# An own order for the first seven slots of a gated cross-attention and feed-forward kernel

## The chip, the cores and the metric

The kernel runs on one core of one Trainium2 chip. The metric is the device time of one execution in microseconds (us), the median of the runs of one job. The engines of the core have names of their own in the profile: PE is TensorE (matrix products and transposes, PEld its weight loads), DVE is VectorE, ACT is ScalarE, POOL is GpSimd, SP is SyncE, which here only starts DMAs (SPq, ACTq and so on are the queues of the engines). Each engine works through its own instructions in order, and they wait for one another on semaphores.

## The reference, cut to what matters

```python
def reference(x, ctx, g_xattn, g_ffn, Wq, Wk, Wv, w_gate, w_up, w_down):   # x, ctx: 64 x 64 x 256
    x = x + tanh(g_xattn) * xattn(layernorm(x), ctx)
    x = x + tanh(g_ffn) * ffn(layernorm(x))
    return x

def xattn(x, context):              # 32 heads of 8
    q, k_raw, v_raw = x @ Wq.T, context @ Wk.T, context @ Wv.T
    kv = concatenate([k_raw, v_raw], -1).reshape(b, m, 32, 8, 2)   # k and v interleaved
    q, k = rmsnorm(q), rmsnorm(k)   # per head: t * rsqrt(mean(t * t) + 1e-6)
    attn = softmax(einsum('bhnd,bhmd->bhnm', q, k) * 8 ** -0.5)
    return einsum('bhnm,bhmd->bhnd', attn, v)

def ffn(x):                         # 256 -> 1024 -> 256
    return (silu(x @ w_gate.T) * (x @ w_up.T)) @ w_down.T
```

## The kernel before

**Tiling.** 64 batch rows of 64 tokens are taken two at a time: 32 pairs of 128 tokens, one token per partition. Four pairs make a group, and the feed-forward part works on a whole group (512 tokens). Large products are made of three (`product`, L311): every operand is split into a high part and a rest (`_hi`, `_lo`), and hi x hi, hi x lo and lo x hi are added. So each weight has to be loaded into `stage`, copied to its high part on ScalarE and its rest taken on VectorE (`split_weights`, L471 and L592); there are eight pieces, two for q/k/v (`w_qkv`), four for gate and up (`w_up`), two for down (`w_down`).

**Slots.** The order is written by hand. `slots` (L94) calls each engine's `emit(s)` 40 times, once a slot; within slot s the engine works on several pairs of different age: `s.back(1)` is the pair before s, and so on. `run` (L101) leaves out pairs that don't exist. Slot s holds, for pair s, LayerNorm and the transposes of its x and context; for s-1 the projection, the RMS norm of q and k, and their split into two fp16 parts (`q4`, `kz`); for s-2 the scores and exponentials and half of attention; for s-3 the rest of attention, its division by the sums, the residual and the second LayerNorm; for s-4 the transposes of the normed tokens (`yT`). From slot 7 on each slot also has up to six feed-forward pieces (`FFN_PIECES`, L36): G and U are the gate and up product of one of eight hidden chunks, D is half of a down product of one pair. The slots before the first of these are called the fill here.

**The path of one pair.** LayerNorm statistics on VectorE (L602, L607), variance + eps and its power -1/2 on GpSimd (L786, L791), norm on VectorE (`xn`, L611), transposes on TensorE (L324, L327), `tT_hi` on ScalarE (L486), `tT_lo` on VectorE (L617), projection on TensorE: twelve products for q and k ("qk"), six for v. Squares on ScalarE (`sq`, L502), their sums (`ss`, L622), half means (L627) and a first guess of the inverse root (`rqk`, L633) on VectorE, then three Newton steps of four small instructions each on GpSimd (`newton`, L793 to L806: `nt`, `nt`, `nt`, `rqk`). VectorE multiplies (`qk_norm`, L639) and makes q's high and low fp16 part (L649, L654), ScalarE k's high part (`kz`, L515), GpSimd k's low part (L812). SP transposes q (`flip_q`, L273) and k (`flip_k`, two DMAs, L281) into `qT` and `kT`. Then 16 score products (L367), two exponentials (L482), 16 more and two more exponentials, attention (L382) in two halves, a copy (`oT`, L521), transposes back (L392), inverses (L659), normalising (L664), residual (`xr`, L671), the second LayerNorm (L676 to L685, L786 and L791 again), two transposes (L400), `yT_hi` (L506) and `yT_lo` (L691).

**Single buffers.** `rqk`, `half_ms`, `nt`, `qk32`, `q4`, `kz`, `qT`, `kT`, `tT_hi` and `tT_lo` hold one pair. `qk_norm` waits until the low part of the pair before is made, `k_high` until its `kT` has landed, `flip_q` until its scores are done. `filling(s)` (L117) is true for the first six pairs; in it the q/k products use two banks by turns. v's products and the input transposes share one bank (`v_ps`, L200), so the transposes wait until v is taken (`v_taken`, L321).

The two waits on which transposed data meets a single buffer:

```python
            def flip_q(s):
                wait(sp, S["s_done"], s.done(1, ROUNDS))
                sp.wait_ge(S["lo_q"], s.done())
```
```python
            def k_high(s):
                act.wait_ge(S["norm_done"], s.done())
                wait(act, S["kT_done"], s.done(1, 32))
```

## Time and profile before

| | |
|---|---|
| median of 3 runs | 511.33 us (510.01 to 511.89) |
| the profiled execution | 509.56 us |
| its span, first to last instruction | 507.7 us |
| TensorE busy | 466.9 us, 92% of the span |
| VectorE, GpSimd, ScalarE busy | 346.4, 303.0, 266.3 us (68%, 60%, 52%) |
| mean granted TensorE clock | 0.959 of full speed |

The profile names instructions by engine, line and operation, with the tile written and the tiles read (buffer numbers left out, and all PSUM banks called bank). A granted clock of 1.00 is TensorE's full 2.4 GHz, 0.50 is 1.2 GHz. Matrix products overlap in the pipeline, so a step of a chain is read from start to start. What bounds a kernel that fills slowly and then streams is not told by one percentage for the span; it is read stretch by stretch.

### The profile page before, as it was taken

The page shows a single profiled execution, that of the slowest core. Times are in us where ns is not written, and L with a number is a line of the kernel's source. Part 1 is how long each engine was busy: PE and PEld are TensorE (multiplying, and loading weights), DVE is VectorE, ACT ScalarE, POOL GpSimd, SP SyncE. Part 2 cuts the span into 40 slices and gives each one's busy share as a digit, 9 for nine tenths or more (in the row PEclk, how much of TensorE's full clock was granted, in tenths as well). Part 3 has the DMA queues.
Part 4 walks back from the last instruction along what each step waited for, and adds up shares of the span by engine and source line. Part 5 has one row for each costly group of instructions (what it writes and reads, how often), then busy time and mean ns, then how long its engine had stood idle before and what let it go on. Part 6 is the DMA issues. An engine that isn't in the chain of part 4 may idle for free.

```text
span 507.7 us, 13761 instructions
## 1 busy us (share of the span) xinstructions
PE 466.9 (92%) x5504; PEld 399.9 (79%) x5504; DVE 346.4 (68%) x783; ACT 266.3 (52%) x586; POOL 303.0 (60%) x649
## 2 busy tenths in 40 slices
PE   3364757999999999999999999999999999999997
PEld 3353656888988899888988898888988898879887
DVE  5657666588678876788578866788568866654441
ACT  3455555666356654665456644666456635651340
POOL 1555766577557774777567765677567765742340
PEclk9659688999999999999999999999999999999999
DMA  7267454445454335545463336544454444320101
GB/s 227 38 158 171 90 108 84 65 83 86 77 115 73 68 70 86 114 75 85 84 125 72 72 69 109 82 81 76 75 127 85 78 68 93 56 45 1 43 0 43
DMA packets 117135, 42.58 MB, mean 84 GB/s; under 512 B 102992, under 2 KB 116304, under 8 KB 117072
## 3 DMA queue, kind: packets, MB, share of 16 engines
q1 hardware_dynamic: 112800, 37.50, 40.0%
q10 hardware_dynamic: 4272, 4.20, 2.6%
q8 instruction: 44, 0.72, 0.6%
q14 instruction: 19, 0.16, 0.1%
HBM read 12.32 MB, written 4.19 MB: 33 GB/s over the span
## 4 chain that ended last, share of the span: by engine, by line
PE 83%; DVE 5%; POOL 3%; ACT 3%; issue 3%; DMA 2%; SPq 1%; POOLq 0%; DVEq 0%; ACTq 0%
PE bank L314 23%; PE bank L315 21%; PE bank L316 21%; PE bank L382 7%; PE bank L367 4%; PE bank L392 2%; PE bank L400 2%; PE bank L324 1%; PE bank L327 1%; DVE wup_lo L594 1%; DMA kT<-kz 1%; POOL nt L799 1%; POOL rqk L806 1%; POOL nt L801 1%; DMA stage<-w_qkv 1%
## 5 line engine op out<-in xcount | busy, mean ns | idle before, releaser
L821 POOL TENSOR_TENSOR h_lo<-hb,h_hi 128x512 fp32r<-128x512 f32 x64 | 82.7, 1292 | 56.1 <-ACT h_hi L536 55.4
L314 PE MATMUL bank<-yT_hi,wup_hi 128*128 128x512 f32 x256 | 105.4, 412 | 0.0
L315 PE MATMUL bank<-yT_lo,wup_hi 128*128 128x512 f32 x256 | 101.6, 397 | 0.0
L316 PE MATMUL bank<-yT_hi,wup_lo 128*128 128x512 f32 x256 | 101.3, 396 | 0.0
L812 POOL TENSOR_TENSOR kz<-qk,kz 128x256 f16<-128x256 f32 x64 | 48.7, 780 | 46.9 <-ACT kz L515 46.9
L314 PE MATMUL bank<-wdn_hi,h_hi 128*128 128x256 f32 x256 | 74.2, 290 | 0.1
L482 ACT ACTIVATE p<-bank 128x512 f32<-128x512 f32 x128 | 69.0, 594 | 7.2 <-PE bank L367 7.2
L316 PE MATMUL bank<-wdn_hi,h_lo 128*128 128x256 f32 x256 | 72.0, 281 | 0.0
L315 PE MATMUL bank<-wdn_lo,h_hi 128*128 128x256 f32 x256 | 71.9, 281 | 0.0
L536 ACT ACTIVATE h_hi<-hb 128x512 fp32r<-128x512 f32 x64 | 40.3, 629 | 52.8 <-DVE hb L715 52.8
L314 PE MATMUL bank<-wqkv_hi,tT_hi 128*128 128x256 f32 x192 | 61.3, 319 | 4.2 <-DVE tT_lo L617 4.2
L710 DVE SCALAR_TENSOR_TENSOR hb<-hb,bank 128x512 f32<-128x512 f32 x64 | 43.2, 676 | 28.2 <-ACT hb L532 28.1
L532 ACT ACTIVATE hb<-bank 128x512 f32<-128x512 f32 x64 | 38.0, 594 | 45.4 <-PE bank L316 45.3
L314 PEld LDWEIGHTS bank<-yT_hi,wup_hi 128*128 128x128 f32 x256 | 48.1, 188 | 12.0 <-issue 0.2
L316 PEld LDWEIGHTS bank<-yT_hi,wup_lo 128*128 128x128 f32 x256 | 48.3, 189 | 11.8
L315 PE MATMUL bank<-wqkv_lo,tT_hi 128*128 128x256 f32 x192 | 57.4, 299 | 0.0
L316 PE MATMUL bank<-wqkv_hi,tT_lo 128*128 128x256 f32 x192 | 57.3, 298 | 0.0
L315 PEld LDWEIGHTS bank<-yT_lo,wup_hi 128*128 128x128 f32 x256 | 48.3, 189 | 8.9
L715 DVE TENSOR_TENSOR hb<-hb,bank 128x512 f32<-128x512 f32 x64 | 43.9, 685 | 9.2 <-PE bank L316 3.9
L314 PEld LDWEIGHTS bank<-wdn_hi,h_hi 128*128 128x128 f32 x256 | 48.3, 189 | 1.9 <-DVE hb L710 0.5
L315 PEld LDWEIGHTS bank<-wdn_lo,h_hi 128*128 128x128 f32 x256 | 48.5, 189 | 0.0
L316 PEld LDWEIGHTS bank<-wdn_hi,h_lo 128*128 128x128 f32 x256 | 48.3, 189 | 0.0
(69 smaller groups left out, 934.6 us busy)
## 6 DMA issues: line engine op xcount, KB each, us to landing
xbuf<-x SPq DMA_DIRECT2D x32, 128.0 KB, 2.1
cbuf<-ctx_in SPq DMA_DIRECT2D x32, 128.0 KB, 2.2
out<-obuf ACTq DMA_DIRECT2D x7, 512.0 KB, 3.2
stage<-w_up SPq DMA_DIRECT2D x4, 512.0 KB, 4.7
kT<-kz SPq DMA_TRANSPOSE x64, 4.4
stage<-w_down SPq DMA_DIRECT2D x2, 512.0 KB, 5.2
stage<-w_qkv SPq DMA_DIRECT2D x2, 384.0 KB, 3.8
qT<-q SPq DMA_TRANSPOSE x32, 3.3
```

Source lines behind the costliest of these rows:

```text
L314: mm(o, lh, rh, start=first, stop=False)
L315: mm(o, lh, rl, start=False, stop=False)
L316: return mm(o, ll, rh, start=False, stop=last)
L367: last = mm(o[:, tt, b, :], kT[rows, b, g, :, :].rearrange("p a m -> p (a m)"), qT[rows, g, b, :], start=True, stop=True)
L382: last = mm(o_ps[32 * j:32 * j + 32, col:col + SEQ], vz[:, s.ring(2), t, b, :, :].rearrange("p a c -> p (a c)"), p32[:, r, u, tt * P + b * ...
L482: nc.scalar.activation(p32[:, r, u, :], s_ps[u][:, :], ACT.Exp, scale=SCALE).then_inc(S["p_done"], 1)
L532: nc.scalar.activation(hb[:, c % 3, :], ffn_bank(piece)[:, :], ACT.Tanh, scale=0.5).then_inc(S["tanh_done"], 1)
L536: nc.scalar.activation(h_hi[:, c, :], hb[:, c % 3, :], ACT.Copy).then_inc(S["h_hi_done"], 1)
L710: v.scalar_tensor_tensor(out=buf, in0=buf, scalar=1.0, in1=ffn_bank(piece)[:, :], op0=ALU.add, op1=ALU.mult).then_inc(S["gt_done"], 1)
L715: v.tensor_tensor(buf, buf, ffn_bank(piece)[:, :], ALU.mult).then_inc(S["h_done"], 1)
L812: last = g.tensor_tensor(kz_rows(1, a), k32(a), kz_rows(0, a), ALU.subtract)
L821: g.tensor_tensor(h_lo[:, c, :], hb[:, c % 3, :], h_hi[:, c, :].bitcast(F32), ALU.subtract).then_inc(S["h_lo_done"], 1)
```

## The change

- The first seven slots (`FILL_PAIRS` 6 to 7) get an order of their own, `emit_filling`, on TensorE, ScalarE, VectorE and GpSimd.
- In them the projection of pair s stands in slot s, right after its transposes, not in slot s+1, and so do its squares, sums, guess and first Newton step. The other two Newton steps stand in slot s+1.
- LayerNorm of the input is a slot ahead: slot s norms pair s+1. To allow it SP loads x and context two pairs ahead (`AHEAD`), and `xbuf` has eight places for four.
- One weight piece is split in each of the slots 0 to 5; before, two in each of the slots 1 to 3. SP's load of the next piece stands ahead of the slot's q and k transposes.
- In the fill, v is projected into a bank of the feed-forward part, so that the input transposes don't wait for its copy.
- VectorE: inverses and normalising stand ahead of the sums, the residual behind the guess; the second norm (`yn`) comes a slot later. ScalarE: the squares stand ahead of the exponentials and the split, the latter between the two pairs of exponentials.
- The zero fills of `vz` and `kz` stand ahead of the first LayerNorm and of the first weight split.
- For the first group the gate and up pieces are dealt 6, 6, 4 to the slots 7, 8, 9; before, 4, 6, 6. The first gate product thereby stands ahead of slot 7's transposes.

The core of the diff:

```diff
+FIRST_PIECES = [[], [(kind, c) for c in range(3) for kind in "GU"], [(kind, c) for c in range(3, 6) for kind in "GU"],
+                [(kind, c) for c in range(6, CH) for kind in "GU"]]
...
+    def pair(self):
+        return GROUP * self.grp + self.q
...
     def pieces(self):
+        if self.grp == 1:
+            return FIRST_PIECES[self.q] + [None] * (6 - len(FIRST_PIECES[self.q]))
...
-FILL_PAIRS = 6
+FILL_PAIRS = 7
+AHEAD = 2
...
-        xbuf = sb("xbuf", [P, 4, DIM])
+        xbuf = sb("xbuf", [P, 8, DIM])
...
-        v_ps = tr_ps[:, 0:DIM]
+        def v_ps(s):
+            return (ffn_ps[0] if filling(s) else tr_ps)[:, 0:DIM]
...
         def split_in_slot(s):
-            if s.grp > 0 or not 1 <= s.q <= 3:
-                return []
-            return [QKV_PIECES + 2 * s.q - 2, QKV_PIECES + 2 * s.q - 1]
+            i = QKV_PIECES + s.pair()
+            return [i] if i < len(pieces) else []
...
             def load_pair(s):
...
-                wait(sp, S["x1_done"], s.done(4))
-                sp.dma_start(xbuf[:, s.q, :], x_t[s.turn, pair, :, :]).then_inc(x_in[s.q], 16)
+                wait(sp, S["x1_done"], s.done(8))
+                wait(sp, S["tr_done"], s.done(4))
+                sp.dma_start(xbuf[:, s.ring(8), :], x_t[s.turn, pair, :, :]).then_inc(x_in[s.q], 16)
...
             def emit(s):
-                if s.grp > 0:
-                    run(load_pair, s)
+                if s.pair() + AHEAD >= GROUP:
+                    run(load_pair, s.back(-AHEAD))
+                if QKV_PIECES <= s.pair() < len(pieces) - 2:
+                    load_weights(s.pair() + 2)
...
-                if s.grp == 0 and s.q >= 2:
-                    load_weights(2 * s.q)
-                    load_weights(2 * s.q + 1)
...
             def transposes(s):
...
-                wait(pe, S["v_taken"], s.done(1))
+                if not filling(s.back(1)):
+                    wait(pe, S["v_taken"], s.done(1))
...
                 if part == "qk":
-                    wait(pe, S["norm_done"], s.done(2 if filling(s.back(1)) else 1))
+                    wait(pe, S["norm_done"], s.done(2 if filling(s) else 1))
...
                 else:
-                    one(v_ps, 1, 2 * DIM).then_inc(S["v_done"], 1)
+                    wait(pe, S["v_taken"], s.done(1))
+                    one(v_ps(s), 1, 2 * DIM).then_inc(S["v_done"], 1)
...
-                        pe.wait_ge(S["norm_done"], FILL_PAIRS)
...
+                if s.grp == 1 and n == 1:
+                    pe.wait_ge(S["norm_done"], FILL_PAIRS // 2 * 2)
+                if s.grp == 1 and n == 2:
+                    pe.wait_ge(S["v_taken"], FILL_PAIRS)
...
-            def emit(s):
-                run(project, s.back(1), "qk")
+            def emit_filling(s):
+                run(transposes, s)
...
-                run(project, s.back(1), "v")
+                run(project, s, "qk")
+                run(out_transposes, s.back(3))
+                run(scores, s.back(2), 0)
+                run(project, s, "v")
+                run(scores, s.back(2), 1)
+                run(attend, s.back(2), 0)
+            def emit(s):
+                if filling(s):
+                    emit_filling(s)
+                    return
+                if not filling(s.back(1)):
+                    run(project, s.back(1), "qk")
+                run(attend, s.back(3), 1)
+                run(y_transposes, s.back(4))
+                if not filling(s.back(1)):
+                    run(project, s.back(1), "v")
...
-                    heads = v_ps[SEQ * b:SEQ * (b + 1), :].rearrange("p (t a d) -> p t a d", a=2, d=HD)
+                    heads = v_ps(s)[SEQ * b:SEQ * (b + 1), :].rearrange("p (t a d) -> p t a d", a=2, d=HD)
...
+            def emit_filling(s):
+                if not is_first(s):
+                    run(t_hi, s)
+                run(take_oT, s.back(3))
+                run(y_hi, s.back(4))
+                run(take_v, s.back(1))
+                run(squares, s)
+                run(k_high, s.back(1))
+                run(exps, s.back(2), 0)
+                split_more(s)
+                run(exps, s.back(2), 1)
             def emit(s):
-                run(squares, s.back(1))
+                if filling(s):
+                    emit_filling(s)
+                    return
+                if not filling(s.back(1)):
+                    run(squares, s.back(1))
...
-                if not is_first(s):
-                    run(t_hi, s)
+                run(t_hi, s)
...
-                split_more(s)
...
+            v.memset(vz_flat[:, :], 0.0).then_inc(S["zeroed"], 1)
...
             def first_stats(s):
...
-                v.bn_stats(st1[:, :], xbuf[:, s.q, :]).then_inc(S["bn1"], 1)
+                v.bn_stats(st1[:, :], xbuf[:, s.ring(8), :]).then_inc(S["bn1"], 1)
...
             def first_norm(s):
...
-                v.tensor_scalar(xn[:, s.ring(2), :], xbuf[:, s.q, :], mv1[:, 0:1], rstd1[:, 0:1],
+                v.tensor_scalar(xn[:, s.ring(2), :], xbuf[:, s.ring(8), :], mv1[:, 0:1], rstd1[:, 0:1],
...
             def residual(s):
...
-                v.scalar_tensor_tensor(out=xr[:, s.ring(8), :], in0=asum[:, :], scalar=tgates[:, 0:1], in1=xbuf[:, s.q, :],
+                v.scalar_tensor_tensor(out=xr[:, s.ring(8), :], in0=asum[:, :], scalar=tgates[:, 0:1], in1=xbuf[:, s.ring(8), :],
...
-            def zero_and_halve_gate():
-                v.memset(vz_flat[:, :], 0.0).then_inc(S["zeroed"], 1)
+            def ones_and_zeros():
...
+            def halve_gate():
...
+            def emit_filling(s):
+                run(first_stats, s.back(-1))
+                run(first_mean, s.back(-1))
+                run(second_norm, s.back(4))
+                if not is_first(s):
+                    run(t_lo, s)
+                run(y_lo, s.back(4))
+                run(first_norm, s.back(-1))
+                run(qk_norm, s.back(1))
+                run(q_high, s.back(1))
+                run(q_low, s.back(1))
+                run(inverses, s.back(3))
+                run(normalize, s.back(3))
+                run(sums_of_squares, s)
+                run(half_means, s)
+                run(guess, s)
+                run(residual, s.back(3))
+                run(second_stats, s.back(3))
+                run(second_mean, s.back(3))
+                split_more(s)
             def emit(s):
-                if not is_first(s):
+                if filling(s):
+                    emit_filling(s)
+                    return
+                if filling(s.back(1)):
+                    run(second_norm, s.back(4))
+                else:
...
-                run(sums_of_squares, s.back(1))
-                run(half_means, s.back(1))
-                run(guess, s.back(1))
-                if not is_first(s):
+                    run(sums_of_squares, s.back(1))
+                    run(half_means, s.back(1))
+                    run(guess, s.back(1))
...
-                if not is_first(s):
-                    run(t_lo, s)
+                run(t_lo, s)
...
-                split_more(s)
...
+            ones_and_zeros()
...
-            zero_and_halve_gate()
+            halve_gate()
...
+            def emit_filling(s):
+                run(newton, s.back(1), 1)
+                run(variance, s.back(-1), mv1, ve1, "1")
+                run(rstd, s.back(-1), ve1, rstd1, "1")
+                run(newton, s.back(1), 2)
+                run(k_low, s.back(1))
+                run(newton, s, 0)
+                run(variance, s.back(3), mv2, ve2, "2")
+                run(rstd, s.back(3), ve2, rstd2, "2")
             def emit(s):
-                run(variance, s, mv1, ve1, "1")
-                run(rstd, s, ve1, rstd1, "1")
-                run(newton, s.back(1), 0)
+                if filling(s):
+                    emit_filling(s)
+                    return
+                if not filling(s.back(1)):
+                    run(variance, s, mv1, ve1, "1")
+                    run(rstd, s, ve1, rstd1, "1")
+                    run(newton, s.back(1), 0)
...
+            run(variance, FIRST, mv1, ve1, "1")
+            run(rstd, FIRST, ve1, rstd1, "1")
...
```

How rows move, first on VectorE from one pair's `qk` (norm) on, in the middle of the fill. Before:

```order
L639 TENSOR_TENSOR qk<-bank,rqk 128x512
L649 CAST q<-qk 128x64x8
L654 TENSOR_TENSOR q<-qk,q 128x64x8
L685 TENSOR_SCALAR yn<-xr,mv,rstd 128x256
L602 BN_STATS st<-xbuf 128x6
L606 MEMSET spare 128x1
L607 BN_AGGR mv<-st 128x2
L622 TENSOR_REDUCE ss<-sq 128x64
L627 TENSOR_SCALAR half_ms<-ss 128x64
L633 TENSOR_SCALAR rqk<-half_ms 128x64
L611 TENSOR_SCALAR xn<-xbuf,mv,rstd 128x256
L691 TENSOR_TENSOR yT_lo<-bank,yT_hi 128x2x128
```

Now:

```order
L687 TENSOR_TENSOR qk<-bank,rqk 128x512
L697 CAST q<-qk 128x64x8
L702 TENSOR_TENSOR q<-qk,q 128x64x8
L707 RECIPROCAL rinv<-bank 128x32
L712 TENSOR_TENSOR asum<-bank,rinv 128x256
L670 TENSOR_REDUCE ss<-sq 128x64
L675 TENSOR_SCALAR half_ms<-ss 128x64
L681 TENSOR_SCALAR rqk<-half_ms 128x64
L719 SCALAR_TENSOR_TENSOR xr<-asum,tgates,xbuf 128x256
L724 BN_STATS st<-xr 128x6
L728 MEMSET spare 128x1
L729 BN_AGGR mv<-st 128x2
```

The sums of the next pair follow q's two parts after the inverse and the normalising only; the residual, the split of a weight and the statistics come behind the guess (`rqk`).

On GpSimd between the low part of one k (`kz`) and that of the next, in the middle of the fill. Before, one pair's three Newton steps in a row:

```order
L812 TENSOR_TENSOR kz<-qk,kz 128x8x2x16 x2
L786 TENSOR_TENSOR ve<-mv,eps 128x1
L791 TENSOR_TENSOR rstd<-ve,neg_half 128x1
L799 TENSOR_TENSOR nt<-half_ms,rqk 128x64
L801 TENSOR_TENSOR nt<-nt,rqk 128x64
L803 TENSOR_TENSOR nt<-one_and_half,nt 128x64
L806 TENSOR_TENSOR rqk<-rqk,nt 128x64
L799 TENSOR_TENSOR nt<-half_ms,rqk 128x64
L801 TENSOR_TENSOR nt<-nt,rqk 128x64
L803 TENSOR_TENSOR nt<-one_and_half,nt 128x64
L806 TENSOR_TENSOR rqk<-rqk,nt 128x64
L799 TENSOR_TENSOR nt<-half_ms,rqk 128x64
```

Now the first step, two instructions for the second LayerNorm of an older pair, the second step, and two for the first LayerNorm of a younger one (the third step follows these):

```order
L886 TENSOR_TENSOR kz<-qk,kz 128x8x2x16 x2
L873 TENSOR_TENSOR nt<-half_ms,rqk 128x64
L875 TENSOR_TENSOR nt<-nt,rqk 128x64
L877 TENSOR_TENSOR nt<-one_and_half,nt 128x64
L880 TENSOR_TENSOR rqk<-rqk,nt 128x64
L860 TENSOR_TENSOR ve<-mv,eps 128x1
L865 TENSOR_TENSOR rstd<-ve,neg_half 128x1
L873 TENSOR_TENSOR nt<-half_ms,rqk 128x64
L875 TENSOR_TENSOR nt<-nt,rqk 128x64
L877 TENSOR_TENSOR nt<-one_and_half,nt 128x64
L880 TENSOR_TENSOR rqk<-rqk,nt 128x64
L860 TENSOR_TENSOR ve<-mv,eps 128x1
```

Both variance pairs of a slot stand between Newton steps; before, one stood ahead of them and one behind.

On TensorE at the first gate product. Before (the rows ahead are the last of pair 6's v projection):

```order
L316 MATMUL bank<-wqkv_hi,tT_lo 128x256
L392 MATMUL bank<-ident,oT 128x128 x4
L324 MATMUL bank<-ident,xn 128x128 x2
L327 MATMUL bank<-ident,cbuf 128x128 x2
L367 MATMUL bank<-qT,kT 128x64 x16
L314 MATMUL bank<-yT_hi,wup_hi 128x512
```

Now:

```order
L396 MATMUL bank<-p,vz 32x64 x32
L414 MATMUL bank<-ident,yn 128x128 x2
L326 MATMUL bank<-yT_hi,wup_hi 128x512
L327 MATMUL bank<-yT_lo,wup_hi 128x512
L328 MATMUL bank<-yT_hi,wup_lo 128x512
L326 MATMUL bank<-yT_hi,wup_hi 128x512
L327 MATMUL bank<-yT_lo,wup_hi 128x512
L328 MATMUL bank<-yT_hi,wup_lo 128x512
L406 MATMUL bank<-ident,oT 128x128 x4
L337 MATMUL bank<-ident,xn 128x128 x2
L340 MATMUL bank<-ident,cbuf 128x128 x2
L381 MATMUL bank<-qT,kT 128x64 x16
```

The first gate product follows the transposes of `yn` at once, and slot 7 has no projection ahead of it any more.

## Rows read from the trace of the kernel before

**Rows 1.** Windows: engines' busy time, PEclk is the granted clock; stretches of the span.
```profile
0.00:86.47 86.47, 49.07 (x682) 41.82 (x682) 55.20 (x129) 43.24 (x94) 46.25 (x129) 0.78 0.56 128
...
87.60:90.90 3.30, 3.30 (x53) 2.29 (x52) 2.26 (x6) 2.31 (x6) 2.20 (x4) 0.51 0.21 37
...
90.90:500.00 409.10, 408.43 (x4726) 350.12 (x4726) 287.23 (x645) 219.75 (x485) 254.24 (x516) 1.00 0.41 76
```

**Rows 2.** VectorE in order of time (start us, us, instruction): `qk` of pairs 0, 4, 5.
```profile
19.13 0.69 DVE L639 TENSOR_TENSOR qk<-bank,rqk 128x512 f32<-128x512 f32 x1 [2.39 <-POOL rqk L806]
...
65.27 0.69 DVE L639 TENSOR_TENSOR qk<-bank,rqk 128x512 f32<-128x512 f32 x1 [0.56 <-POOL rqk L806]
...
76.78 0.69 DVE L639 TENSOR_TENSOR qk<-bank,rqk 128x512 f32<-128x512 f32 x1 [1.09 <-POOL rqk L806]
```

**Rows 3.** In order of time, pair 5: projection, sum, Newton's first instruction.
```profile
67.14 0.58 PE L314 MATMUL bank<-wqkv_hi,tT_hi 128*128 128x256 f32 x1
...
70.74 0.69 DVE L622 TENSOR_REDUCE ss<-sq 128x64 f32<-128x512 f32 x1 [2.36 <-ACT sq L502]
...
71.97 0.42 POOL L799 TENSOR_TENSOR nt<-half_ms,rqk 128x64 f32<-128x64 f32 x1 [2.69 <-DVE rqk L633]
```

**Rows 4.** VectorE in order of time: q's low part, inverse, residual.
```profile
66.45 0.69 DVE L654 TENSOR_TENSOR q<-qk,q 128x512 f16<-128x512 f32 x1
...
72.45 0.35 DVE L659 RECIPROCAL rinv<-bank 128x32 f32<-128x32 f32 x1
...
73.30 0.53 DVE L671 SCALAR_TENSOR_TENSOR xr<-asum,tgates,xbuf 128x256 f32<-128x256 f32 x1
```

**Rows 5.** ScalarE and GpSimd in order of time: exponentials, k's parts, a variance pair.
```profile
65.02 1.09 ACT L482 ACTIVATE p<-bank 128x512 f32<-128x512 f32 x2 [1.59 <-PE bank L367]
...
65.99 0.72 ACT L515 ACTIVATE kz<-qk 128x256 f16<-128x256 f32 x2
...
66.80 1.56 POOL L812 TENSOR_TENSOR kz<-qk,kz 128x256 f16<-128x256 f32 x2 [0.78 <-ACT kz L515]
...
76.70 0.19 POOL L786 TENSOR_TENSOR ve<-mv,eps 128x1 f32<-128x1 f32 x1
...
76.97 0.55 POOL L791 TENSOR_TENSOR rstd<-ve,neg_half 128x1 f32<-128x1 f32 x1
```

**Rows 6.** SP's queue and TensorE: pair 5's transposes and first scores.
```profile
78.73 1.23 SPq L273 DMA_TRANSPOSE qT<-q  x1
...
80.01 3.47 SPq L281 DMA_TRANSPOSE kT<-kz  x2
...
86.13 0.41 PE L367 MATMUL bank<-qT,kT 64*128 64x64 f16 x16 [2.24 <-issue]
```

**Rows 7.** TensorE and VectorE at the start: pair 0's projection and sum.
```profile
8.77 0.55 PE L314 MATMUL bank<-wqkv_hi,tT_hi 128*128 128x256 f32 x1 [2.73 <-DVE tT_lo L617]
...
13.11 0.69 DVE L622 TENSOR_REDUCE ss<-sq 128x64 f32<-128x512 f32 x1
```

**Rows 8.** In order of time, the second norm to `yT`: VectorE, TensorE, ScalarE, VectorE.
```profile
78.57 0.76 DVE L685 TENSOR_SCALAR yn<-xr,mv,rstd 128x256 f32<-128x256 f32 x1
...
80.86 0.44 PE L400 MATMUL bank<-ident,yn 128*128 128x128 f32 x2
...
81.51 0.38 ACT L506 ACTIVATE yT_hi<-bank 128x256 fp32r<-128x256 f32 x1
...
82.15 0.42 DVE L691 TENSOR_TENSOR yT_lo<-bank,yT_hi 128x256 fp32r<-128x256 f32 x1
```

**Rows 9.** TensorE in the stream: from the out-transposes to the next gate product.
```profile
113.17 0.60 PE L392 MATMUL bank<-ident,oT 128*128 128x128 f32 x4
...
114.48 0.50 PE L314 MATMUL bank<-yT_hi,wup_hi 128*128 128x512 f32 x1
```

**Rows 10.** VectorE in order of time: two pairs of weight splits.
```profile
21.56 2.82 DVE L594 TENSOR_TENSOR wup_lo<-stage,wup_hi 128x1024 fp32r<-128x1024 f32 x2 [0.55 <-ACT wup_hi L473]
...
46.47 2.36 DVE L594 TENSOR_TENSOR wdn_lo<-stage,wdn_hi 128x1024 fp32r<-128x1024 f32 x2 [0.84 <-ACT wdn_hi L473]
```


## The prediction

> **What bounds the kernel now.** I read the windows first [rows 1]. From 90.9 us on TensorE is busy for 408.43 of 409.10 us at full clock: that stretch is a pure TensorE stream, and no reordering of other engines shortens it. Up to 86.47 us, where the first gate product (bank<-yT, wup) starts, TensorE is busy for only 49.07 us and idle for 37.4 us, at a mean granted clock of 0.78. So what the change can win lies in the fill, and it reaches the end only as an earlier start of the stream.
>
> The second view is the order of time in the fill. Call Qk the start of VectorE's normalising product (qk) of pair k. Q0 is 19.13, Q4 65.27, Q5 76.78 [rows 2]: 57.65 us for five slots, 11.5 us each. What sets it stands in [rows 3]: the q/k projection of pair 5 starts at 67.14, behind pair 3's attention; VectorE's sum follows 3.60 us later (12 products, then the squares), GpSimd's Newton steps start at 71.97, and Q5 comes at 76.78. Projection, sum and Newton stand in one row, and ahead of them is an attention whose transposed keys have to land first: pair 5's scores start at 86.13, Q5 + 9.35 [rows 6].
>
> **The change, part by part.** *Start.* The memsets leave the path. Pair 0's projection starts at 8.77, so its sum could start at 8.77 + 3.60 = 12.37; it starts at 13.11 [rows 3, 7]: 0.74 us won. But between pair 0's Newton steps now stands the variance and rstd of pair 2, 76.70 to 77.52 = 0.82 us in the row that I take for it [rows 5]. So Q0 stays at 19.2. Bounds: 0.8 us won, if that pair of instructions were hidden, to 0.1 lost.
>
> *Projection in the pair's own slot.* Behind pair k's scores now stands the projection of pair k + 3, not k + 2. That loop is 9.35 from Q to the scores, 3.60 from projection to sum, 1.23 and 4.81 for seeds and Newton [rows 2, 3], two variance pairs 1.64, and between scores and projection the exponentials, attention, transposes and the tT copies, for which I allow 4.5 us: 25.1 us for three slots, 8.4 us a slot. It drops below the next loop, and would stay below it at 10 us for the piece that I only allow for.
>
> *The new bound: one rqk buffer, VectorE and GpSimd in turn.* The seed of pair k + 1 may be written only after Qk has read rqk. From Qk it is 1.18 us to q's low part, 0.69 for that, 0.85 for inverse and normalise (rinv to xr), 1.23 from ss to the first nt: 3.95 us [rows 2 to 4]. Then Newton, 71.97 to 76.78, 4.81 us, with two variance pairs now between its steps, 1.64. Period **10.40 us**. GpSimd's low part of k ends at Qk + 3.09 (65.27 to 66.80 + 1.56) [rows 2, 5], ahead of 3.95, and hides. The split, now one a slot (2.36 us for two [rows 10]), stands on VectorE beside Newton: VectorE's list from seed to next qk comes to some 5.3 us by its durations, the split's 1.2 among them, and Newton with its pairs lasts 6.45. It hides with 1.1 us to spare, and past that each us costs one.
>
> Slots 1 and 2 have no inverse and one variance pair, and k's low part ends last there: 3.09 + 0.08 + 4.81 + 0.82 = 8.80. So Q1 = 28.0 and Q2 = 36.8.
>
> *The wait that comes next.* ScalarE's high part of k + 1 (kz) waits until the keys of k are transposed. Now the transpose of q issues at Q5 + 1.95 and that of k at Q5 + 3.23, 6.12 before the scores [rows 6]. In the new order the transpose of q, which waits for the second scores of the pair before, waits longer: those scores need exponentials that stand behind kz on ScalarE. That is 0.72 to kz, 0.72 for it, 1.09 for the exponentials [rows 5], 0.41 to 0.6 for the scores, 0.1 of hand-overs: Q + 3.1 to 3.2. Then 1.28 to the transpose of k and 6.12: keys at Q + 10.6. They are wanted at the next Q + 0.72 = Q + 11.1, half a microsecond of room. In slot 3 there is none, since the period ahead was 8.8: keys of pair 1 at 38.6, wanted at 37.5. From there 0.72, 0.08, 1.56 (k's low part), 0.08 and 6.45 give Q3 = 47.5. Then Q4 = 57.9 and Q5 = 68.3, against 65.27 and 76.78.
>
> *SP.* Each slot's load of x, context and one weight now stands ahead of the transposes. Their waits ask for input transposes two slots back, a residual three slots back and a split two slots back, all done by then, and the transposes behind them wait for more recent work. Free. TensorE's wait on v_taken moves from the input transposes to the next v projection; the copies have most of a slot for it. Free. The ring of eight and the loads two ahead cost nothing in the stream, and gain nothing: it has 0.67 us of idle time in all [rows 1].
>
> *Start of the stream.* The first gate product needs group 0's last yT. Pair 6's Newton starts at 68.3 + 3.95 = 72.25; a third of 4.81 and one variance pair later it is 74.7; then yn, two transposes, high part and low part, 0.76 + 0.44 + 0.38 + 0.42 [rows 8], with hand-overs 2.1: **76.8 us**, against 86.47. Ahead of it the old kernel had already done out-transposes, input transposes and 16 scores, in the stream 113.17 to 114.48 = 1.31 us [rows 9]; these now come behind. Net 9.67 - 1.31 = 8.36 us. The old stream ran 3.3 us from 87.6 at a granted 0.51, which lost about 1.6 us [rows 1]; the new one begins after a longer lull of TensorE, and I let it lose 0.5 us more. That leaves **7.9 us**. Six up and gate products in slot 7 instead of four only shift work within the stream. VectorE's qk of pair 6 stands behind the first up product's event, near 84; its keys land at 93.3 and TensorE gets to those scores near 95: 2 us of room.
>
> The profiled execution took 509.56 us (span 507.7, 1.9 around it), 1.8 below the median of 511.33 and just below the lowest of the three. By its own sum the new one is 501.7; against the median, 503.4, which I take.
>
> *A rule against the change.* The two splits at 46.47 took 2.36 us; the two at 21.56 took 2.82 [rows 10], and they began beside GpSimd's low part of pair 0, which starts at Q0 + 1.53 and lasts 1.56 by pair 4's row [rows 2, 5]. The new order puts each split beside Newton. The Trainium skill (GPSIMD Engine Reference, 1. Specifications) says that GpSimd's SBUF interfaces are shared with VectorE and contend with an instruction that has two SBUF inputs; the split is one, and the 0.46 us agrees that something is shared. By the row VectorE pays, inside its 1.1 us to spare, and the sum stays at 503.4. If GpSimd pays, it is rival 4.
>
> **Rivals.**
> 1. *The key transposes become the bound.* For: half a microsecond of room, and every slot's loads ahead of them in one queue. Against: the same transposes landed 6.12 us after issue with the old loads. If keys land 1.3 us later, the period is 11.2 in four slots: 3.2 us lost, gain 4.7, **506.6**.
> 2. *The variance pairs hide between Newton's steps.* Then the key loop bounds: 0.72 + 1.09 + 0.6 + 1.28 + 6.12 = 9.8 us. That is 0.6 us in three slots and the start's 0.8: gain 10.5, **500.8**.
> 3. *The gain is handed back in slots 7 to 9.* TensorE is in order: if pair 6's keys or an event of VectorE come late, the stream stalls. Against: 2 us of room. A stall of 6 us or more would leave the time within 0.5%, **510**.
> 4. *Slower: GpSimd is held by VectorE's two-input instructions.* Then the split (1.2 to 1.4) and the residual (about 0.5) add to Newton: 10.4 becomes 12.1 to 12.3. That is 1.7 to 1.9 us in six slots, and the same in slot 7 where Newton is ahead of the first yT: up to 13 us against 7.9, 5 us slower at worst, **514** to 516. It decides from 1.3 us of delay a slot. Against: Newton's steps beside the residual of pair 3 were as long as the rest, 71.97 to 76.78 in 4.81 us with the residual at 73.30 in them [rows 2 to 4].
>
> **How the numbers follow.** Forecast 0.60 (gain 6 to 9.5), rival 1 0.20, rival 2 0.09, rival 3 0.06, rival 4 0.05. Range: 500.3, just past rival 2, to 507.5, the worse side of rival 1; outside are rivals 3 and 4. A measurement tells 0.5%, 2.6 us, from no change. Faster by more: 0.60 + 0.20 + 0.09 = 0.89; same 0.06; slower 0.05.
>
> **What would show it.** Right: steps of Q of 8.8 us, then of 10.4, and Q5 near 68; the first product with wup near 76.8; GpSimd without a gap from first nt to last rqk, two ve/rstd pairs inside; the transposes of q released by scores; TensorE's waits under 1 us after 77. Wrong: kz on ScalarE waiting for the DMA of kT in slots 4 to 6 (rival 1), nt or rqk much over 0.33 us beside a split (rival 4), scores of slots 8 and 9 waiting (rival 3), or a granted clock at the 1.2 GHz level for more than 5 us after the first wup product.

## The result and the profile after

The changed kernel takes **507.69 us** (505.74 to 508.37, six runs) against 510.94 (510.01 to 512.25, six runs) for the kernel before on the same chip: ratio 0.9927, interval 0.9906 to 0.9947. It is 3.3 us faster, not 7.9. The profiled execution is the fastest of its six, 505.74 us with a span of 503.9; before it was 509.56 and 507.7. Repeated in a later job, the same kernel took 507.08 us (506.01 to 508.52, nine runs), ratio 0.9936 [0.9915, 0.9958].

Windows of TensorE after; the columns are those of [rows 1].
```profile
0.00:80.19 80.19, 47.94 (x659) 40.96 (x659) 52.15 (x125) 41.82 (x92) 49.69 (x126) 0.81 0.64 138
80.19:83.50 3.31, 2.51 (x14) 1.95 (x14) 0.97 (x3) 1.63 (x4) 0.94 (x3) 1.00 0.84 134
83.50:130.00 46.50, 44.99 (x573) 37.82 (x574) 37.26 (x82) 28.73 (x63) 32.20 (x65) 1.00 0.38 74
130.00:495.00 365.00, 364.19 (x4209) 312.58 (x4208) 253.47 (x571) 193.89 (x428) 223.77 (x455) 1.00 0.42 75
```
The stream starts at 80.19 us instead of 86.47, 3.4 us later than forecast. It starts at full clock (1.00, where [rows 1] has 0.51 for 3.3 us), but it has gaps now: 0.80, 1.51 and 0.81 us of idle TensorE in the last three windows, 3.1 in all, where before there was 0.67.

VectorE after, the `qk` products that [rows 2] showed for before (pairs 0 to 6).
```profile
20.06 0.69 DVE L687 TENSOR_TENSOR qk<-bank,rqk 128x512 f32<-128x512 f32 x1 [1.04 <-POOL rqk L880]
29.67 0.69 DVE L687 TENSOR_TENSOR qk<-bank,rqk 128x512 f32<-128x512 f32 x1 [1.03 <-POOL rqk L880]
39.46 0.69 DVE L687 TENSOR_TENSOR qk<-bank,rqk 128x512 f32<-128x512 f32 x1 [1.03 <-POOL rqk L880]
50.34 0.69 DVE L687 TENSOR_TENSOR qk<-bank,rqk 128x512 f32<-128x512 f32 x1 [1.04 <-POOL rqk L880]
61.22 0.69 DVE L687 TENSOR_TENSOR qk<-bank,rqk 128x512 f32<-128x512 f32 x1 [1.04 <-POOL rqk L880]
72.10 0.69 DVE L687 TENSOR_TENSOR qk<-bank,rqk 128x512 f32<-128x512 f32 x1 [1.04 <-POOL rqk L880]
86.20 0.68 DVE L687 TENSOR_TENSOR qk<-bank,rqk 128x512 f32<-128x512 f32 x1
```
Those of pairs 0 to 5 wait for the last Newton step, and VectorE has idled for 1.03 or 1.04 us when they start, so GpSimd ends last, as forecast. The steps are 9.61, 9.79, 10.88, 10.88 and 10.88 us instead of 8.80, 8.80, 10.7, 10.4 and 10.4.

One turn of that loop, VectorE first, then GpSimd.
```profile
42.93 0.20 DVE L681 TENSOR_SCALAR rqk<-half_ms 128x64 int32<-128x64 int32 x1
43.03 0.48 DVE L719 SCALAR_TENSOR_TENSOR xr<-asum,tgates,xbuf 128x256 f32<-128x256 f32 x1
43.55 0.43 DVE L724 BATCH_NORM_STATS2 st<-xr 128x6 f32<-128x256 f32 x1
44.11 1.19 DVE L642 TENSOR_TENSOR wup_lo<-stage,wup_hi 128x1024 fp32r<-128x1024 f32 x1
```
```profile
43.20 0.50 POOL L873 TENSOR_TENSOR nt<-half_ms,rqk 128x64 f32<-128x64 f32 x1 [0.36 <-DVE rqk L681]
43.77 0.32 POOL L875 TENSOR_TENSOR nt<-nt,rqk 128x64 f32<-128x64 f32 x1
44.17 1.28 POOL L877 TENSOR_TENSOR nt<-one_and_half,nt 128x64 f32<-128x64 f32 x1
45.53 0.32 POOL L880 TENSOR_TENSOR rqk<-rqk,nt 128x64 f32<-128x64 f32 x1
45.81 0.19 POOL L860 TENSOR_TENSOR ve<-mv,eps 128x1 f32<-128x1 f32 x1
46.08 0.55 POOL L865 TENSOR_TENSOR rstd<-ve,neg_half 128x1 f32<-128x1 f32 x1
46.59 0.32 POOL L873 TENSOR_TENSOR nt<-half_ms,rqk 128x64 f32<-128x64 f32 x1
47.39 0.29 POOL L877 TENSOR_TENSOR nt<-one_and_half,nt 128x64 f32<-128x64 f32 x1
```
The `nt` that begins at 44.17, 0.06 us after VectorE's split, lasts 1.28 us and ends 0.15 behind it; the same instruction takes 0.29 at 47.39. The first `nt`, at 43.20 beside the residual, lasts 0.50 instead of 0.32. Each of the slots 0 to 5, those with a split, has one such long instruction: 1.23, 1.23, 1.41, 1.28, 1.29 and 1.29 us. VectorE's split is not lengthened (1.19 to 1.23 us). That is the mechanism of rival 4, at about half its price.

### The profile page after: what moved, and what is told of

Same layout as the page of the kernel before. It is cut to its first block, busy times and chain, and to the rows that moved or that the text cites. A ratio compares the mean times of both kernels' runs of the same rounds, so it can differ in the third digit from the quotient of the medians.

```text
span 503.9 us, 13784 instructions
## 1 busy us (share of the span) xinstructions
PE 465.9 (92%) x5504; PEld 399.4 (79%) x5504; DVE 345.3 (69%) x783; ACT 266.1 (53%) x586; POOL 306.6 (61%) x649
## 4 chain that ended last, share of the span: by engine, by line
PE 74%; POOL 12%; DVE 8%; issue 3%; ACT 1%; DMA 1%; SPq 1%; POOLq 0%; ACTq 0%; DVEq 0%
PE bank L326 21%; PE bank L327 19%; PE bank L328 19%; PE bank L396 5%; PE bank L381 3%; POOL nt L873 3%; POOL nt L877 2%; PE bank L406 2%; POOL nt L875 2%; PE bank L414 2%; POOL rqk L880 2%; POOL rstd L865 2%; DVE qk L687 1%; PE bank L340 1%; PE bank L337 1%
## 5 line engine op out<-in xcount | busy, mean ns | idle before, releaser
L326 PEld LDWEIGHTS bank<-wqkv_hi,tT_hi 128*128 128x128 f32 x192 | 40.4, 210 | 14.6 <-issue 9.2
```

Source lines behind the costliest of these rows:

```text
L326: mm(o, lh, rh, start=first, stop=False)
```

## The experiments

**Theory A.** VectorE's split, with two inputs in SBUF, holds GpSimd out for as long as it runs, about 0.9 us a slot. **Rival B.** The split is harmless, and the slots are long for another reason: the keys' transposes, VectorE's list, or the row of Newton steps itself. The first four kernels vary the split alone. The diffs are cut: conditions, waits and casts of type (`bitcast`) are left out.

**e1**, the low parts written by ScalarE. The low parts of the six gate, up and down pieces are zeros here, so the products that read them add nothing; all instructions on TensorE stay.
```diff
 ScalarE:  activation(pieces[i][1], staged(i), Copy)
+          activation(pieces[i][2], staged(i), Copy, scale=0.0).then_inc(w_lo)
-VectorE:  tensor_tensor(pieces[i][2], staged(i), pieces[i][1], subtract).then_inc(w_lo)
```


> Leaves out part of the computation: the low parts of the gate, up and down weights are written as zeros, by ScalarE, right behind their high parts; VectorE has no weight split in the fill. Theory A (VectorE's split holds GpSimd's Newton step beside it): in the changed kernel one nt a slot takes 1.23 to 1.41 us where the others take 0.29 to 0.49. Here all are under 0.5, each step of Q is 0.9 to 1.0 us shorter, down to 9.9 in slots 3 to 5 where the transposed keys allow it (they allow 9.8), the first wup product starts 4.5 to 5.5 us before 80.19, and the time falls by 3.5 to 5.5 us. Theory B (the long nt is GpSimd's own, for instance its first step after a pause): nt stays at 1.2 to 1.3, steps stay at 9.6 and 10.9, the time is the same within 1 us. Theory C (the key transposes set the steps of 10.9): nt falls under 0.5 but the steps stay at 10.9, kz on ScalarE waits for the DMA of kT, and the time falls by under 1.5 us.

504.84 us (504.01 to 505.23), ratio 0.9903 [0.9878, 0.9928]. No Newton instruction is over 0.51 us, and the steps are 8.74 and 8.73, then 11.17, 10.76 and 10.31. The first two are what the forecast had; the later ones have a new wait, ScalarE's high part of k.
```profile
40.08 0.72 ACT L550 ACTIVATE kz<-qk 128x256 f16<-128x256 f32 x2 [2.67 <-DMA kT<-kz]
...
50.95 0.72 ACT L550 ACTIVATE kz<-qk 128x256 f16<-128x256 f32 x2 [2.71 <-DMA kT<-kz]
```
In the changed kernel only the high part at 40.73 has this wait (2.64 us); here all four from slot 3 on have it. So the split is the cause of the first bound, and the keys' loop is right behind it. That loop was expected to allow 9.8 us, and it doesn't: the stream starts at 78.34, 1.85 us ahead of the changed kernel and not 4.5 to 5.5, and the time falls by less than the 3.5 us expected.

**e2**, a fill in the split's place. Here too the low parts of the six pieces are zeros and add nothing, but VectorE writes them, which writes as many elements and reads none.
```diff
-v.tensor_tensor(pieces[i][2], staged(i), pieces[i][1], subtract)
+v.memset(pieces[i][2], 0.0)
```


> Leaves out part of the computation: in place of each split of a gate, up or down weight VectorE writes zeros of the same size with a memset, an instruction that reads nothing, at the same place; ScalarE's work is that of the changed kernel. Theory A (what holds GpSimd is an instruction with two inputs in SBUF): nt beside it is under 0.5 us, steps of Q as without any split, first wup product at 75 to 76. Theory A' (any long VectorE instruction that writes SBUF holds GpSimd): nt beside it is 0.8 to 1.3 us, steps as in the changed kernel. Theory B (GpSimd's own): as A' with nt at exactly 1.2 to 1.3.

505.35 us (503.58 to 505.75), ratio 0.9912 [0.9886, 0.9937]; first steps 8.73 and 8.74. The later ones are 11.21, 10.96 and 10.62, with kz waiting for the DMA as in e1, and the first product comes at 78.47, not at 75 to 76: the keys' loop shows without e1's added work on ScalarE too. The fill and the Newton steps beside it:
```profile
31.95 0.91 DVE L645 MEMSET wup_lo<- 128x1024 f32 x1 [0.33 <-ACT wup_hi L506]
```
```profile
32.10 0.32 POOL L878 TENSOR_TENSOR nt<-nt,rqk 128x64 f32<-128x64 f32 x1
32.50 0.29 POOL L880 TENSOR_TENSOR nt<-one_and_half,nt 128x64 f32<-128x64 f32 x1
```
VectorE is occupied and writes the same tile, and GpSimd runs undisturbed. Neither VectorE's list nor its writes hold it.

**e3**, the split made twice, the first time into a scratch tile.
```diff
+v.tensor_tensor(scratch, staged(i), pieces[i][1], subtract)
 v.tensor_tensor(pieces[i][2], staged(i), pieces[i][1], subtract)
```


> Each split of a gate, up or down weight is computed twice on VectorE, first into a scratch tile. Theory A: GpSimd is held for both, a step of Q grows by 1.0 to 1.2 us in all six slots, one or two nt of about 1.2 us each or one of 2.4; the first wup product comes 6 to 7 us later, near 87, and the time grows by 5 to 7 us, to more than before the change. Rival (the split costs only VectorE's own time, which hides in the waits of 1.04 us before qk and 2.6 or 0.2 to 0.8 before xn and yn): the steps grow by under 0.3 us and the time by under 2 us.

513.18 us (512.51 to 513.62), ratio 1.0071 [1.0050, 1.0092]. Steps 10.50, 10.67, 11.78, 11.77, 11.78: each 0.9 longer than in the changed kernel. VectorE, then GpSimd, in one slot:
```profile
46.96 1.21 DVE L645 TENSOR_TENSOR scratch<-stage,wup_hi 128x1024 f32<-128x1024 f32 x1
48.09 1.32 DVE L646 TENSOR_TENSOR wup_lo<-stage,wup_hi 128x1024 fp32r<-128x1024 f32 x1
```
```profile
47.02 1.30 POOL L881 TENSOR_TENSOR nt<-one_and_half,nt 128x64 f32<-128x64 f32 x1
48.40 1.18 POOL L884 TENSOR_TENSOR rqk<-rqk,nt 128x64 f32<-128x64 f32 x1
```
Two splits hold two instructions, one after the other. The price is 0.9 us for each split, a little under the 1.0 to 1.2 expected; theory A stands.

**e4**, the down weights' splits in slot 7.
```diff
+if s.pair() == FILL_PAIRS: return [UP_PIECES, UP_PIECES + 1]
-return [i] if i < len(pieces) else []
+return [i] if i < UP_PIECES else []
```


> The splits of the two down weights move from slots 4 and 5 to slot 7, where VectorE waits 2.4 us for the first gate event and GpSimd idles for 6.4 us. Theory A: the steps of Q in slots 4 and 5 fall from 10.88 to 9.8 to 10.0, the first wup product starts about 2 us earlier, near 78.3, and the time falls by 1.5 to 2 us. Rival: the steps don't change and the time is the same within 0.5 us or 1 us slower, since slot 7 has more to do.

506.01 us (505.42 to 506.17), ratio 0.9929 [0.9909, 0.9949]. The two slots without a split go from 10.88 to 9.91 and 9.90, slots 1 and 2, with one, stay at 9.63 and 9.81. That is again the 0.97 us of one split a slot. Slot 3, with a split, takes 11.12, 0.24 more than before, with kz waiting 2.43 us for the DMA. The first product comes at 79.18 instead of 80.19, a gain of 1.0 us where 2 were expected, and the time can't be told from that of the changed kernel with confidence.

**The second bound.** The next kernels ask what the keys' loop is worth. First the changed kernel again (**f1**), for comparison.

> The changed kernel once more, for a comparison on the same chip with the three that follow. Every theory expects the same stages as in its first profile: steps of 9.6, 9.8 and three of 10.9 us between the qk products, the first product of the gate stream near 80.2 us, and 507 to 508 us in all.

507.08 us; steps 9.61, 9.80, 10.94, 10.88, 10.87; first product at 80.39.

**f2**: e1, zeros in place of the low parts, with two buffers for the transposed queries and keys.
```diff
-qT = sb("qT", [P, GRP_T, 2, SEQ], F16)
-kT = sb("kT", [P, 2, GRP_T, 2, SEQ], F16)
+qT = sb("qT", [P, 2, GRP_T, 2, SEQ], F16)
+kT = sb("kT", [P, 2, 2, GRP_T, 2, SEQ], F16)
...
-wait(sp, S["s_done"], s.done(1, ROUNDS))
+wait(sp, S["s_done"], s.done(2, ROUNDS))
```


> As e1 (ScalarE writes zeros for the low parts, so the products that read them add nothing) and with two buffers for the transposed queries and keys, so that the transposes of one pair don't wait for the scores of the one before. Theory two causes (GpSimd held by the split in every slot, 0.9 us each, and the loop over the single key buffer, 10.3 to 11.2 us a turn, close behind): both are gone, so the steps are 8.7 and 8.7 in the first two slots and about 9.9 in the next three, no kz waits for a DMA, the first product of the stream starts at 76 to 77 us, 1.5 to 2 us ahead of e1's 78.3, and the time is 502.5 to 504. Rival, the keys' loop is set by the latency of the transposes themselves and of their issue, not by the buffer: the steps stay at 10.3 to 11.2 and the time at 504.8.

501.31 us (500.70 to 502.71), ratio 0.9827 [0.9796, 0.9858]. The steps are 8.72, 8.74, 9.90, 9.91 and 9.91, the first product comes at 74.64. One high part of k waits for a DMA, for 0.48 us. The loop over the single key buffer was the second bound, and 9.9 is the undisturbed period of the `rqk` loop. Both the start of the stream and the time are better than expected (76 to 77 and 502.5 to 504).

**f3**, the whole computation: the late down splits of e4 and the two buffers of f2.

> The whole computation: as e4 (the splits of the down weights moved to slot 7) and with the two buffers for queries and keys. Theory two causes: steps of 9.6 and 9.8 in slots 1 and 2 (the splits still there), 10.9 for the third, then 9.9 and 9.9 without waits of kz for a DMA; first product of the stream at 78.5 to 79.2 and 505 to 506 us. Rival, the key loop alone bounds slots 4 and 5 in e4: a further 1 us or more, 504.5 to 505.

505.87 us (505.48 to 506.78), ratio 0.9911 [0.9884, 0.9939]; steps 9.63, 9.81, 10.90, 9.90, 9.91. As theory A has it: with the splits in slots 0 to 3, the second buffer adds next to nothing to the late splits.

**f4**, the first group's pieces dealt 4, 6, 6. In the changed kernel TensorE waits in slot 10, behind slot 9 with its four pieces:
```profile
120.10 0.44 PE L414 MATMUL bank<-ident,yn 128*128 128x128 f32 x2 [0.66 <-DVE yn L733]
...
124.33 0.41 PE L381 MATMUL bank<-qT,kT 64*128 64x64 f16 x16 [0.80 <-issue]
```
```diff
-[..range(3)..], [..range(3, 6)..], [..range(6, CH)..]
+[..range(2)..], [..range(2, 5)..], [..range(5, CH)..]
```


> The changed kernel with the sixteen pieces of the first group dealt 4, 6 and 6 to slots 7 to 9 in place of 6, 6 and 4. Theory, the 0.66 and 0.80 us that TensorE waits in slot 10 of the changed kernel come from the short slot 9, which leaves VectorE and the scores too little cover: they go, 1 to 1.5 us, and part comes back where slot 7 is now short, at the scores of slot 8; in sum 0.3 to 1 us faster than the changed kernel. Rival, the same waits appear in slot 8 in full: no difference.

506.37 us (506.23 to 506.73), ratio 0.9920 [0.9893, 0.9947]. TensorE's wait for yn is gone and that for the scores falls from 2.2 us in two places (f1) to 0.5 in one. The gain on the changed kernel, 0.7 us, is less than the intervals can tell.

**A cure for the first bound.** The low parts have to be right, so the split has to stay. But `tT_lo` is also a subtraction, with one input in PSUM, and in the changed kernel it runs beside the `nt` of 0.29 us at 47.39 shown above:
```profile
46.99 0.68 DVE L665 TENSOR_TENSOR tT_lo<-bank,tT_hi 128x512 fp32r<-128x512 f32 x1
```
So ScalarE copies each half of the piece's high part into a PSUM bank that is unused until the stream, and VectorE subtracts from there.
```diff
 ScalarE, behind the copy into pieces[i][1]:
+  activation(ffn_ps[1], pieces[i][1][:, 0:512], Copy).then_inc(w_ps)
 ScalarE, next slot, ahead of take_v:
+  activation(ffn_ps[1], pieces[i][1][:, 512:1024], Copy).then_inc(w_ps)
-VectorE:  tensor_tensor(pieces[i][2], staged(i), pieces[i][1], subtract)
+VectorE:  tensor_tensor(pieces[i][2][:, 0:512], staged(i)[:, 0:512], ffn_ps[1], subtract)
 VectorE, next slot, behind first_norm:
+  tensor_tensor(pieces[i][2][:, 512:1024], staged(i)[:, 512:1024], ffn_ps[1], subtract)
```
This is **g1**, the whole computation with one key buffer.

> The whole computation. ScalarE copies each half of a rounded weight slot, 512 columns, into a PSUM bank that is unused until the stream, and VectorE subtracts from there: two instructions of 128x512 with one input in SBUF and one in PSUM, the first beside Newton, the second behind the first_norm of the next slot. Theory (GpSimd is held only while VectorE reads two inputs in SBUF; the tT_lo of the same form runs beside Newton's 0.29 to 0.32 us steps without lengthening them): no nt over 0.5 us, steps 8.7 and 8.7 in the first two slots, then the keys' loop as in e1, 10.3 to 11.2; 504.8 to 505.5. Rival (any two-input read of VectorE, or its writes of fp32r, hold GpSimd): nt of 0.7 to 1.2 us and steps of 9.3 to 9.8, 507.

504.41 us (503.01 to 506.11), ratio 0.9889 [0.9869, 0.9910], 0.4 us under what was expected. Steps 8.71 and 8.71, then 11.16, 10.75, 10.28 with the waits of e1: the hold is gone, the keys' loop is left.

**g2** adds the two buffers of f2.

> The whole computation, g1 with the two buffers for transposed queries and keys of f2. Theory: as f2 but with the true low parts: steps 8.7, 8.7, 9.9, 9.9, 9.9; first product of the stream at 74.6 to 75.2; 501.3 to 502.3, faster than both kernels. Rival: ScalarE's two copies of 0.6 us in each slot delay the squares or take_v and give back 0.5 us a slot, 503.5 to 504.5.

**501.70 us** (501.10 to 502.06), ratio 0.9832 [0.9814, 0.9849]; steps 8.71, 8.72, 9.90, 9.89, 9.89; first product at 74.78. VectorE's split and GpSimd's Newton steps side by side:
```profile
41.66 0.66 DVE L653 TENSOR_TENSOR wup_lo<-stage,bank 128x512 fp32r<-128x512 f32 x1
```
```profile
41.31 0.32 POOL L895 TENSOR_TENSOR nt<-nt,rqk 128x64 f32<-128x64 f32 x1
41.71 0.29 POOL L897 TENSOR_TENSOR nt<-one_and_half,nt 128x64 f32<-128x64 f32 x1
42.09 0.33 POOL L900 TENSOR_TENSOR rqk<-rqk,nt 128x64 f32<-128x64 f32 x1
```
The whole computation, and no instruction is held by it.

**g3** adds the dealing of f4.

> g2 with the sixteen first pieces dealt 4, 6, 6 as in f4. Theory: the waits of TensorE in slot 10 shrink by 0.5 to 0.9 us, 500.6 to 501.8. Rival: they reappear in slots 8 and 9, within 0.2 us of g2.

**500.88 us** (500.63 to 501.37), ratio 0.9818 [0.9801, 0.9835], the best of all: 9.6 us under the kernel before and 6 to 7 under the changed one. The 0.8 us to g2 are what was expected, but the intervals of the two overlap.

**g4**, the split in four quarters, both inputs in SBUF, on the changed kernel.
```diff
-v.tensor_tensor(pieces[i][2], staged(i), pieces[i][1], subtract)
+for n in range(4):
+    c = slice(256 * n, 256 * n + 256)
+    v.tensor_tensor(pieces[i][2][:, c], staged(i)[:, c], pieces[i][1][:, c], subtract)
```


> The changed kernel with each split of the six w_up and w_down slots issued as four instructions of 256 columns in place of one of 1,024, all with both inputs in SBUF. Theory (a GpSimd instruction waits for the end of the VectorE instruction that runs when it starts): no nt of 1.2 us; instead two to four of 0.45 to 0.55 us each slot as beside the residual, in sum 0.5 to 0.8 us a slot against 0.9, 506 to 507. Rival (VectorE keeps GpSimd out as long as it has such instructions back to back): one nt of 1.2 us or more as before, 507.

505.98 us (505.21 to 506.19), ratio 0.9917 [0.9902, 0.9932]; steps 9.00, 9.18, 11.01, 10.75, 10.42. VectorE, then GpSimd:
```profile
23.59 1.76 DVE L647 TENSOR_TENSOR wup_lo<-stage,wup_hi 128x256 fp32r<-128x256 f32 x4
```
```profile
23.75 0.43 POOL L879 TENSOR_TENSOR nt<-half_ms,rqk 128x64 f32<-128x64 f32 x1 [0.36 <-DVE rqk L687]
24.27 0.38 POOL L881 TENSOR_TENSOR nt<-nt,rqk 128x64 f32<-128x64 f32 x1
24.72 0.35 POOL L883 TENSOR_TENSOR nt<-one_and_half,nt 128x64 f32<-128x64 f32 x1
25.15 0.38 POOL L886 TENSOR_TENSOR rqk<-rqk,nt 128x64 f32<-128x64 f32 x1
```
Four Newton instructions are each 0.06 to 0.11 us longer, 0.29 together instead of 0.9, and now the split pays as well: 1.76 us instead of 1.22. That fits two engines that take turns between instructions. The first two steps are 0.61 us shorter each, more than the 0.1 to 0.4 that the expectation implies; in the later ones kz waits for the DMA, as in e1. The interval of the time overlaps that of the changed kernel.

## Why the prediction was wrong

**The bound and where the gain comes from: right.** The fill was the place, the `rqk` loop sets the slots, and the start of the stream carries the gain. With both causes taken out, the steps that the forecast had at 8.80 measure 8.72 (f2). The loop that it had at 10.40 measures 9.90: there I was 0.5 us too long; by f2 it is 0.2 from seeds and q's part (46.73 to 50.47, 3.74 instead of 3.95) and 0.3 from Newton with its variance pairs (6.17 instead of 6.45). That is why f2 starts its stream at 74.64, 2.2 us ahead of the forecast's 76.8.

**The step that failed: "It hides with 1.1 us to spare", and "By the row VectorE pays".** I costed the split as work beside Newton on its own engine. It lengthens one Newton instruction by 0.9 to 1.1 us in each of six slots, and GpSimd is the engine that ends last. The changed kernel's period from slot 3 on is 9.90 and 0.98 of it. Q0 came at 20.06 instead of 19.2 in the main for the same reason: the kernels with the whole split in place but made once have it at 20.06 to 20.46, those in which nothing is held at 19.37 to 19.93.

The row that misled me was the pair of splits at 21.56, 2.82 us [rows 10]. GpSimd's low part of k had begun there first, and so VectorE waited. From one case in which GpSimd came first I took the loser to be always VectorE. It is the one that starts second: in the new order the split starts 0.06 us ahead of `nt`. The other direction is in the changed kernel too. There `half_ms` on VectorE, which reads one tile only, starts beside GpSimd's low part of k and takes 0.57 us instead of 0.20:
```profile
22.57 0.57 DVE L675 TENSOR_SCALAR half_ms<-ss 128x64 f32<-128x64 f32 x1
```
```profile
21.58 1.51 POOL L886 TENSOR_TENSOR kz<-qk,kz 128x256 f16<-128x256 f32 x2 [1.56 <-ACT kz L548]
```
The Trainium skill states this as an exclusive lock on the port pair that VectorE and GpSimd share: whichever starts first has it for the whole instruction, and the other fully blocks (SBUF — State Buffer, SBUF: two separate sides). It names VectorE's instructions with two SBUF inputs, against a GpSimd instruction that reads SBUF, and those in its 2-port modes. The runs agree on the first: 1.28 us beside the split, 0.29 beside a fill or a split with one input in PSUM. Which mode `half_ms` ran in no trace here shows. The held `nt` ends 0.15 us behind the split, less than its own 0.29, so part of it lies inside the hold. In the prediction I had weighed the sharing, and left this direction to a rival. The first `nt` of pair 5 before the change, 0.42 us [rows 3] instead of 0.32, was a sign of GpSimd being held in the old trace. It stands beside an `xn` on VectorE, and the `nt` beside the residual of 73.30 is 0.06 us longer as well:
```profile
71.80 0.41 DVE L611 TENSOR_SCALAR xn<-xbuf,mv,rstd 128x256 f32<-128x256 f32 x1
...
73.63 0.38 POOL L799 TENSOR_TENSOR nt<-half_ms,rqk 128x64 f32<-128x64 f32 x1
```
I had argued from the sum of 4.81 us, in which 0.1 does not show.

**Rival 4** had the mechanism, with a chance of 0.05. Its price was too high: 0.9 to 1.1 us beside the split and not 1.2 to 1.4, 0.17 beside the residual and not 0.5, and it was added to a period of 10.40 that is 9.90. So the slots came to 10.88 and not to 12.1 or more, the stream starts 3.4 us later than forecast and not 13, and the change stays faster.

**Rival 1, the keys:** in the changed kernel it shows once, in slot 3, where the high part starts at 40.73 and was wanted at 39.46 + 0.72 (0.55 us late, 1.1 forecast); the slots of 10.88 hide the rest. But it is closer than the 9.8 us of my rival 2. In e1 one turn is 10.87 us, from 40.08 to 50.95, and the pieces stand in these rows of ScalarE, TensorE and SP:
```profile
40.71 1.06 ACT L517 ACTIVATE p<-bank 128x512 f32<-128x512 f32 x2
```
```profile
42.05 0.61 PE L381 MATMUL bank<-qT,kT 64*128 64x64 f16 x16
```
```profile
42.69 2.08 SPq L286 DMA_TRANSPOSE qT<-q  x1
44.82 3.26 SPq L294 DMA_TRANSPOSE kT<-kz  x2
```
0.63 to the exponentials, 1.34 to the second scores, 0.64 to the issue of q's transpose, 2.13 to that of k, 6.13 to the next high part. The term that I had mis-sized most is the issue of q's transpose: 2.08 us and not the 1.23 of [rows 6]. In the next turn of e1 it is 1.24, and that turn, from 50.95 to 61.09, is 10.14 us: even so 0.3 over the 9.8. Without the split's hold the forecast would still have missed 76.8 us: e1 starts its stream at 78.34.

**The end of the fill:** 8.09 us from Q5 to the first product, 8.5 forecast. **The stream** gave two errors that nearly cancel. I let it lose 0.5 us more than the old 1.6 to a low clock; it lost none. In place of that TensorE waits 2.4 us more than before, nearly all of it ahead of the first scores (0.85) and in slot 10 (0.66 and 0.80). None of these waits stood in my sum. For the spans: 6.28 earlier, minus 1.31 of deferred work, plus 1.6 of clock, minus 2.4 of waits, is 4.2, and the spans differ by 3.8.

**Part by part of the rest.** No row contradicts what I called free: loads ahead of transposes, and TensorE's wait on v_taken. They were not tried alone, nor were the memsets and the ring.

## What to carry to other kernels

Work that "hides" on another engine hides only if that engine shares nothing with the one on the path. Beside a chain of short GpSimd instructions, give VectorE's two-input instructions one operand in PSUM (g1), cut them in pieces (g4), or put them where GpSimd is idle (e4). Look up a single instruction's duration beside each kind of neighbour, not the sum of a chain. And when a bound falls, have the next one measured: here a loop of 10.88 hid one of 10.3 to 11.2. The cure of the first bound alone (g1) was worth about half of both (g2); the second buffer was tried with all splits in place in no run, and behind the late splits it added next to nothing (f3).

## What the runs showed that I had not expected

- A GpSimd instruction of 0.29 to 0.32 us lasts 1.2 to 1.4 beside a VectorE subtraction of 128x1024 with both inputs in SBUF, 0.49 beside one of 128x256, and is not lengthened beside a fill of 128x1024 or beside a subtraction of 128x512 with one input in PSUM.
- The issue of one transpose of q on SP takes 1.24 to 1.34 us in two slots of the changed kernel and 1.96 to 2.30 in four. With two buffers (f2) it is 1.23 in all four slots from 30 to 59 us. What it is that is longer stays open.
- The stream started at a granted clock of 1.00, the level of 2.4 GHz, in both profiles of the changed kernel, and near the level of 1.2 GHz (0.50 to 0.62 over the first 3.3 us) in the profiles of all eleven other kernels, f4 among them, whose fill is that of the changed kernel. Such a start had cost 1.6 us before the change, and it can be part of why e1, say, starts its stream 2.05 us ahead of f1 and has a span only 1.4 us shorter (503.4 against 504.8). The windows of g2 and g3:
```profile
74.78:78.10 3.32, 3.32 (x13) 2.79 (x14) 0.43 (x1) 1.04 (x3) 0.93 (x3) 0.62 0.52 111
```
```profile
75.13:78.40 3.27, 3.27 (x9) 2.58 (x10) 0.00 (x0) 0.78 (x3) 0.93 (x3) 0.50 0.57 119
```
What decides it was not tried.
